# Attention's inner product and the down projection, merged into products of 256 columns for one sequence at a time

## The chip, the cores and the metric

The kernel runs on one core of a Trainium2 chip. The time is the device time of one execution in microseconds (us); lower is better. The engines go by the names of the profile: PE is TensorE (its matmuls; PEld its weight loads), DVE is VectorE, ACT is ScalarE, POOL is GpSimd, SP is SyncE, which issues nearly all DMAs. Every engine works through its own instructions in order and waits on semaphores that others raise.

## The reference

The input x has 32 sequences of 128 tokens with 512 features. Each sequence carries a mask type, an adapter number, an expert number and three scalars. Four stages are added to x, one after the other:

```python
# 1: pooled attention
attn_in = tanh(x @ W1 + b1)                 # 512 -> 128, shared weights
scores  = attn_in @ v                       # one number per token
p = softmax(where(mask[type], scores, -1e30))
x = x + (p @ x) / cnt
# 2: adapter, its weights chosen by sequence
z = relu(x @ Wd[a] + bd[a])                 # down projection, 512 -> 128
y = x + z @ Wu[a] + bu[a]                   # up projection, 128 -> 512
x = x + layernorm(y) * g[a] + b[a]
# 3: a five-point stencil with a reaction term
x = x + zX * lap_x(x) + zY * lap_y(x) + zR * x * (1 - x)
# 4: MLP with shared and expert columns
h = gelu(x @ W1m + b1m)                     # 512 -> 2048
x = x + concat(h @ W2, h @ We[e]) + biases  # 2048 -> 384 + 128
```

## The kernel before

The work goes in 16 pairs of sequences, 256 tokens each. A step p runs the MLP of pair p in 16 blocks t of 128 hidden features. Per block PE does a first product (`mlp_in`, L1098: 12 matmuls of 256 columns, into `h_ps`) and a second (`mlp_out`, L1131 and L1136: 6 of 512 columns, into `acc`). The first product of a block stands ahead of the second product of the block before it. Between these, step p does the front, that is stages 1 to 3, of the next pair s = p + 1 (`front_piece`, L1262). The table `STEADY` tells at which block each front piece of the pair's sequences j = 0 and 1 stands, and `LOADS` at which block SP asks for each adapter table. Steps 2 to 13 are one loop body (SP, ACT, DVE, POOL; PE's holds step 14 as well), so the orders are written out by hand and are the same in each step.

Most products are made of fp32 values split in two: ACT rounds a tile to its high part (`_hi`, fp32r), DVE subtracts it for the low part (`_lo`), and PE adds three products, hi by hi, hi by lo and lo by hi. For the MLP, ACT makes the gelu in `h_ps` (L573; from block 4 also `h_hi`, L571), DVE casts `h_hi` in blocks 0 to 3 (L829) and subtracts `h_lo` in all (L831). The second product waits for both. The next pair's expert weights are split two blocks at a time beside this, in every even block (L563 on ACT, L798 on DVE).

The front of a pair, for s from 3 on:
- Block 0: the inner product x @ W1, both sequences in one group (L1275, 12 matmuls of 256 columns; weights `l0_w1_hi/lo` stand still, x moves). x is split ahead of it from `xT_raw` into `scratch0` and `scratch1` (ACT L648, DVE L1066, one instruction each). ACT adds b1 and takes the tanh of it (`attention_in`, L580); the result has the 128 inner features on the partitions.
- Block 1: the score (L1154), one product of a matrix of v's copies, `vrep`, with that tanh. DVE adds the mask's penalties (`penalties`, L844 and L852: three passes for each sequence, with the tiles `after`, `before` and `ident`), takes the maximum (`nmax`, L868), and ACT the exponentials (L589). They need another function table than gelu, so ACT has two table loads a pair. DVE finishes the softmax in block 2 (`soft`, L883 to L889).
- Blocks 2 and 5: the down projections of x (`project`, L1164, 4 fp32 products of 128 columns, unsplit), which ACT copies to `th` (L602). The weights lie in `dw_sb`, one buffer for both.
- Blocks 4 to 9: turned softmax weights (L1170; ACT copies L607, L611), their product with the projection (L1175), the pooled x and the up projection (`split_product`, L1192 to L1196), the norm. The up weights lie in `uw_sb`, split by ACT L617 and DVE L803; x itself is split in blocks 1 and 3 (ACT L596, DVE L803).

POOL adds the residual of the pair that was finished last (`residual`, L525, L526) as soon as that pair's output has been stored. SP reads the adapter and expert numbers for a step into registers (L260) at its start, one load each, before it issues anything; then come the store (L335) in block 1, the expert loads (L322), and the rest by their block.

Of the kernel before, what the change touches and what calls it, by code (L numbers as in the profile page):

```python
# [5 lines left out]
F32 = mybir.dt.float32  # L6
# [7 lines left out]
P = 128  # L14
# [18 lines left out]
LOADS = dict(down=(3, 6), lnb=(6, 9), up=(6, 9), ub=(8, 10), gain=(9, 11), shift=(9, 11), xT=7, x=14)  # L33
# [19 lines left out]
MASK_OPS, LAP_OPS = 8, 12  # L53
VREP_OPS, TAB_OPS = 10, 20
# [22 lines left out]
def build(nc, x, xT, ids, kept_src, once_src, l0_w1, dw, uw, ub, lng, lnb,  # L77
          w1, w2, b2, we, be, out):
    with ExitStack() as ctx:
# [13 lines left out]
        shapes = dict(w1=[P, DC, HID], w2e=[P, HC, W2C], l0_w1=[P, DC, P])  # L93
        with ExitStack() as loaded:
            w1_raw, w2e_raw, l0_w1_raw = (loaded.enter_context(nc.sbuf_tensor(f"{n}_raw", shape, F32))
                                                  for n, shape in shapes.items())
        w1_lo, w2e_lo, l0_w1_lo = (sb(f"{n}_lo", shape, F32R) for n, shape in shapes.items())
        w1_hi, w2e_hi, l0_w1_hi = (sb(f"{n}_hi", shapes[n], F32R) for n in ("w1", "w2e", "l0_w1"))
# [18 lines left out]
        xT_hi, xT_lo = (a[:, :].rearrange("p (c n) -> p c n", c=DC) for a in scratch)  # L117
# [7 lines left out]
        dw_sb = sb("dw_sb", [P, DC, P])  # L125
        uw_sb = sb("uw_sb", [P, D])

        def adapter(k):

            spare = res[:, 0, :].rearrange("p (c n) -> p c n", c=DC)  # L130
            if isinstance(k, int) and k in (1, 3):
                return spare, (res[:, 1, :] if k == 1 else uw_sb[:, :])
            return dw_sb[:, :, :], uw_sb[:, :]
# [30 lines left out]
        before = sb("before", [P, P], BF16)  # L164

        kept = sb("kept", [P, HC + 2 + 3 * NSEQ])
# [11 lines left out]
        half = sb("half", [P, 1])  # L178
        unread = sb("unread", [P, 1])
        nmax = sb("nmax", [P, 2])  # L180
        esum = sb("esum", [P, 2])
        den = sb("den", [P, 2])
        rden = sb("rden", [P, 2])
        stats = sb("stats", [P, 2, 6])
        mv = sb("mv", [P, 2, 2])
        vpe = sb("vpe", [P, 2])
        rstd = sb("rstd", [P, 2])
# [49 lines left out]
        zT_done, z_made, up_done = sem("zT_done"), sem("z_made"), sem("up_done")  # L237
        xT_hi_made, xT_lo_made = sem("xT_hi_made"), sem("xT_lo_made")
# [19 lines left out]
        def _(sp):  # L258
# [25 lines left out]
            def load_down(e, j, k):  # L284
                sp.dma_start(adapter(k)[0], dw[bass.ds(e, 1)].rearrange("a (c p) n -> p (a c) n", p=P)).then_inc(dw_in[j], 16)

            def load_up(e, j, k):
                sp.dma_start(adapter(k)[1], uw[bass.ds(e, 1)].rearrange("a p n -> p (a n)")).then_inc(uw_in[j], 16)
# [48 lines left out]
            def load_front(t, s, j, e, at):  # L337

                k = 2 * s + j
                if t == LOADS["down"][at]:  # L340
                    sp.wait_ge(u_done, k)
                    load_down(e, j, k)
                load_rest(t, s, j, e, at)

            def load_rest(t, s, j, e, at):
# [4 lines left out]
                if t == LOADS["up"][at]:  # L350
                    if isinstance(s, int) and s + j <= SPLIT_FROM:
                        sp.wait_ge(up_done, k)
                    else:
                        sp.wait_ge(wide_lo_made[1 - j], 2 * (s + j - SPLIT_FROM))
                    load_up(e, j, k)
# [7 lines left out]
            def opening():  # L363
# [4 lines left out]
                sp.dma_start(kept[:, :], kept_src).then_inc(kept_in, 16)  # L368
# [29 lines left out]
                sp.wait_ge(up_done, 1)  # L398
# [12 lines left out]
            def step(p, front):  # L411
# [5 lines left out]
                if front:  # L417
                    es_next = [index(1, 2 * s + j) for j in range(2)]
                    e1 = index(0, 2 * s + 1)
                if more:  # L420
                    e2 = index(0, 2 * s + 2)
                for t in range(HC):
# [8 lines left out]
                    if front and t == 4:  # L431
                        load_expert_bias(es_next, s)
                    if front and not first:
                        load_front(t, s, 1, e1, 0)
                    if first:
# [27 lines left out]
        def _(pool):  # L463
# [7 lines left out]
            def masks():  # L471
                fill(ident[:, :], 0.0)
                fill(after[:, :], 0.0)
                fill(before[:, :], 0.0)
                fill(half[:, :], -0.5)
                fill(lap, 0.0)
                pool.memset(ones_row, 1.0).then_inc(ones_set, 1)
                pool.wait_ge(masks_made, 5)
                mark(ident[:, :], 1.0, 0, 1, -1, ALU.not_equal)
                mark(after[:, :], 1.0, 0, 1, -1, ALU.is_ge)  # L480
                mark(before[:, :], 1.0, 0, -1, 1, ALU.is_ge)
                mark(lap, 1.0, -1, 1, -1, ALU.not_equal)
                pool.wait_ge(masks_made, 9)
                mark(lap, 1.0, 1, 1, -1, ALU.not_equal)
                pool.wait_ge(masks_made, 10)
# [22 lines left out]
            def root(s, j):  # L508
                pool.wait_ge(vpe_made, 2 * s + j + 1)
                pool.tensor_tensor(rstd[:, j:j + 1], vpe[:, j:j + 1], half[:, :], ALU.pow).then_inc(rstd_made, 1)  # L510
# [39 lines left out]
        def _(act):  # L550
# [40 lines left out]

            def split_x(s, j):
# [20 lines left out]
            def split_up(s, j):  # L613
# [3 lines left out]
                act.copy(wide_hi[j], adapter(2 * s + j)[1]).then_inc(wide_hi_made[j], 1)  # L617
# [26 lines left out]
            def split_xT(s):  # L644

                act.wait_ge(x3_made, 2 * s)
                act.wait_ge(xT_in, 16 * s)
                act.copy(xT_hi, xT_v).then_inc(xT_hi_made, 1)  # L648

            def opening():  # L650
# [6 lines left out]
                act.wait_ge(masks_made, 4)  # L657
                act.activation(rden[:, 0:1], half[:, :], ACT.Tanh)
# [20 lines left out]
                act.activation(unread[:, :], half[:, :], ACT.Gelu)  # L679
# [8 lines left out]
            def step(p, front):  # L688
                s = p + 1
                more = front and not (isinstance(s, int) and s == NPAIR - 1)  # L690
                first = isinstance(p, int) and p == 0
                for t in range(HC):
# [3 lines left out]
                    if front and not first and t == 0:  # L696
# [682 lines left out]
```

## Time and profile before

| what | value |
|---|---|
| median of 3 runs | 874.82 us (874.39 to 876.92) |
| the profiled execution | 874.66 us |
| its span, first to last instruction | 872.8 us |
| PE busy | 866.5 us (99%) |
| DVE busy | 621.3 us (71%) |
| ACT busy | 464.2 us (53%) |
| POOL busy | 112.6 us (13%) |
| granted TensorE clock | 1.0 of full speed |

Busy time of an engine is the time in which one of its instructions runs. Matmuls overlap in the array, so the mean durations of single matmuls add up to more than the time that they take; what one costs in a run of them is the distance from start to start.

### The profile page before, as it was taken

To read this page: it belongs to the slowest core of one execution; us is meant where nothing else is said; L and a number is where in the kernel's file an instruction comes from. 1 tells how busy PE (TensorE), PEld (TensorE's weight loads), DVE (VectorE), ACT (ScalarE), POOL (GpSimd) and SP (SyncE) were. 2 spreads that over 40 slices of the span, in tenths; PEclk is the share of its full clock that TensorE was granted. 3 is DMA by queue.
4 is the path that set the end of the run, shared out by engine and by line. 5 is a ranking of instruction groups with operands and counts; after the bars stand their busy time and mean duration, and the time that the engine had idled before them with its cause. 6 is when DMAs were issued, how large, how long until landed. Compare 5 with 4: busy or idle time off the path is not lost.

```text
span 872.8 us, 18906 instructions
## 1 busy us (share of the span) xinstructions
PE 866.5 (99%) x5524; PEld 780.3 (89%) x5524; DVE 621.3 (71%) x1299; ACT 464.2 (53%) x990; POOL 112.6 (13%) x161
## 2 busy tenths in 40 slices
PE   9999999999999999999999999999999999999998
PEld 6888999999899999999999999999999999998997
DVE  6889577776867868687685777768778686776721
ACT  2865546455555654646555465555555546455432
POOL 4030111110111100111001111001111001110100
PEclk9999999999999999999999999999999999999999
DMA  8985453644636345363544536445363453633300
GB/s 283 332 280 169 120 153 115 171 132 126 161 108 198 103 139 157 115 191 103 148 145 128 161 113 167 135 126 150 112 198 101 140 164 111 186 107 109 100 2 24
DMA packets 145512, 126.21 MB, mean 145 GB/s; under 512 B 12552, under 2 KB 113544, under 8 KB 145486
## 3 DMA queue, kind: packets, MB, share of 16 engines
q1 hardware_dynamic: 144798, 125.61, 48.0%
q10 hardware_dynamic: 688, 0.30, 0.1%
q8 instruction: 11, 0.18, 0.1%
q14 instruction: 15, 0.12, 0.0%
HBM read 101.75 MB, written 8.39 MB: 126 GB/s over the span
## 4 chain that ended last, share of the span: by engine, by line
PE 98%; DVE 1%; ACT 0%; issue 0%; DVEq 0%; ACTq 0%
PE h_ps L1098 42%; PE acc L1131 27%; PE acc L1136 13%; PE turn L1164 3%; PE sc L1275 2%; PE sc L1154 1%; PE wide L1184 1%; PE sc L1175 1%; PE wide L1192 1%; PE turn L1192 1%; PE wide L1194 1%; PE turn L1194 1%; PE turn L1196 1%; PE wide L1196 1%; PE turn L1184 1%; PE small L1217 1%
## 5 line engine op out<-in xcount | busy, mean ns | idle before, releaser
L571 ACT ACTIVATE h_hi<-h_ps,kept 128x256 fp32r<-128x256 f32 x196 | 93.4, 476 | 293.7 <-PE h_ps L1098 293.7
L831 DVE TENSOR_TENSOR h_lo<-h_ps,h_hi 128x256 fp32r<-128x256 f32 x256 | 108.0, 422 | 173.7 <-ACT h_ps L573 171.7
L1131 PE MATMUL acc<-w2e_hi,h_hi 128*128 128x512 f32 x510 | 211.8, 415 | 0.0
L1131 PE MATMUL acc<-w2e_lo,h_hi 128*128 128x512 f32 x510 | 201.1, 394 | 0.0
L1098 PEld LDWEIGHTS h_ps<-x3T_hi,w_hi 128*128 128x128 f32 x1024 | 155.7, 189 | 19.9
L1098 PE MATMUL h_ps<-x3T_hi,w_lo 128*128 128x256 f32 x1024 | 164.5, 283 | 0.0
L1098 PE MATMUL h_ps<-x3T_lo,w_hi 128*128 128x256 f32 x1024 | 164.5, 283 | 0.0
L1098 PE MATMUL h_ps<-x3T_hi,w_hi 128*128 128x256 f32 x1024 | 163.1, 282 | 0.0
L1136 PE MATMUL acc<-w2e_hi,h_lo 128*128 128x512 f32 x510 | 158.4, 391 | 0.0
L573 ACT ACTIVATE h_ps<-h_ps,kept 128x256 f32<-128x256 f32 x256 | 114.7, 448 | 54.6 <-PE h_ps L1098 48.1
L1098 PEld LDWEIGHTS h_ps<-x3T_lo,w_hi 128*128 128x128 f32 x1024 | 141.0, 191 | 0.0
L1098 PEld LDWEIGHTS h_ps<-x3T_hi,w_lo 128*128 128x128 f32 x1024 | 140.7, 191 | 0.1
L1136 PEld LDWEIGHTS acc<-w2e_hi,h_lo 128*128 128x128 f32 x510 | 95.6, 188 | 22.6 <-DVE h_lo L831 0.6
L798 DVE TENSOR_TENSOR w2e_lo<-w2e_raw,w2e_hi 128x512 fp32r<-128x512 f32 x120 | 106.0, 884 | 6.3 <-ACT w2e_hi L563 6.2
L1131 PEld LDWEIGHTS acc<-w2e_lo,h_hi 128*128 128x128 f32 x510 | 96.6, 189 | 13.8 <-issue 0.7
L1131 PEld LDWEIGHTS acc<-w2e_hi,h_hi 128*128 128x128 f32 x510 | 96.4, 189 | 13.2 <-issue 0.7
L525 POOL TENSOR_TENSOR res<-x,b_sb 128x384 f32<-128x384 f32 x32 | 33.4, 1044 | 323.1 <-DMA out_x<-res 303.9
L563 ACT CAST w2e_hi<-w2e_raw 128x512 fp32r<-128x512 f32 x120 | 74.4, 621 | 0.0
L510 POOL TENSOR_TENSOR rstd<-vpe,half 128x1 f32<-128x1 f32 x32 | 18.8, 588 | 309.4 <-DVE vpe L921 309.4
L514 POOL TENSOR_TENSOR ya<-xt 128x510 f32<-128x510 f32 x31 | 32.2, 1037 | 82.8 <-DVE xt L935 82.8
L803 DVE TENSOR_TENSOR scratch<-xt,scratch 128x512 fp32r<-128x512 f32 x28 | 27.9, 998 | 20.4 <-ACT scratch L596 20.4
L829 DVE CAST h_hi<-h_ps 128x256 fp32r<-128x256 f32 x60 | 25.2, 420 | 10.2 <-ACT h_ps L573 10.2
(197 smaller groups left out, 1013.6 us busy)
## 6 DMA issues: line engine op xcount, KB each, us to landing
w2e_raw<-in_we SPq DMA_DIRECT2D x256, 128.0 KB, 2.2
scratch<-xt SPq DMA_DIRECT2D x60, 224.0 KB, 3.5
xt<-in_x SPq DMA_DIRECT2D x16, 512.0 KB, 3.6
out_x<-res SPq DMA_DIRECT2D x32, 256.0 KB, 2.1
lnb_sb<-in_lnb SPq DMA_DIRECT2D x31, 256.0 KB, 4.3
uw_sb<-in_uw SPq DMA_DIRECT2D x31, 256.0 KB, 4.6
lng_sb<-in_lng SPq DMA_DIRECT2D x31, 256.0 KB, 4.2
dw_sb<-in_dw SPq DMA_DIRECT2D x30, 256.0 KB, 3.5
```

Of the source, the lines that this page charges most:

```text
L514: pool.tensor_tensor(ya[:, j, 1:D - 1], xt[:, j, 0:D - 2], xt[:, j, 2:D], ALU.add).then_inc(nb_made, 1)
L525: pool.tensor_tensor(res[:, j, 0:SH], x3[:, j, 0:SH], b2_sb[:, :], ALU.add).then_inc(res_made, 1)
L563: act.copy(experts_of(w2e_hi, c), experts_of(w2e_raw, c)).then_inc(e_hi_made, 1)
L571: act.activation(h_hi[:, t % 2, :], h_slot(t), ACT.Gelu, bias=b1_sb[:, t:t + 1]).then_inc(hi_by_act, 1)
L573: act.activation(h_slot(t), h_slot(t), ACT.Gelu, bias=b1_sb[:, t:t + 1]).then_inc(gelu_made, 1)
L798: dve.tensor_tensor(experts_of(w2e_lo, c), experts_of(w2e_raw, c), experts_of(w2e_hi, c).bitcast(F32), ALU.subtract).then_inc(e_lo_made, 1)
L803: dve.tensor_tensor(wide_lo[j], source, wide_hi[j].bitcast(F32), ALU.subtract).then_inc(wide_lo_made[j], 1)
L831: dve.tensor_tensor(h_lo[:, t % 2, :], h_slot(t), h_hi[:, t % 2, :].bitcast(F32), ALU.subtract).then_inc(h_lo_made, 1)
L1098: last = pe.matmul(h_slot(t), w[:, c, t * P:(t + 1) * P], v[:, c, :], start=(c == 0 and i == 0), stop=(c == DC - 1 and i == 2))
L1131: pe.matmul(acc[j][:, :], h_hi[:, t % 2, j * P:(j + 1) * P], w[:, t, cols], start=(t == 0 and i == 0), stop=False)
L1136: last = pe.matmul(acc[j][:, :], h_lo[:, t % 2, j * P:(j + 1) * P], w2e_hi[:, t, cols], start=False, stop=(t == HC - 1))
L1164: last = pe.matmul(dst, xT_of(s)[:, c, j * P:(j + 1) * P], adapter(2 * s + j)[0][:, c, :], start=(c == 0), stop=(c == DC - 1))
```

## The change

From pair 3 on (`late`), the inner product and the down projection become one product of 256 columns, done for one sequence at a time. The weights lie side by side in one tile, `l0_dw` (`both_raw`, `both_hi`, `both_lo`; the printed order has it as `l_dw`): columns 0 to 127 hold the inner weights, columns 128 to 255 the down weights of the sequence in turn. Now x stands still and the weights move, so that tokens are on the partitions of the result `sc[:, 0, :]`. The table `LATE` places the two groups in blocks 0 and 3.

- The down weights need a split: ACT and DVE make that of sequence 0 in block 14 of the step before, that of sequence 1 in block 2. SP asks for sequence 1's down weights in block 0, ahead of the store and of all else in the step; it reads one register more for that.
- Bias and score are made with tokens on the partitions: ACT copies the projection (`keep_projected`), DVE adds a row of b1, ACT takes the tanh, DVE multiplies by a row of v and sums. PE turns that column, broadcast, into the row of scores (`late_score`). The rows come by two DMAs in step 1.
- Maximum, exponential and softmax are done by sequence: blocks 1 and 2, and blocks 4 and 5.
- The split of x has one instruction for each sequence. Sequence 1's x for the pooled product is split in block 4 in place of 3.
- The penalties need two passes in place of three, the tile `before` is gone, the up weights go to `ya[:, j]`, and small tiles share one buffer.

```diff
+LATE = dict(inner=(0, 3), scores=(1, 4), soft=(2, 5), split_x=(1, 4), down=2, down_next=14)
+LOADS = dict(down=(3, 6), lnb=(6, 9), up=(1, 3), ub=(8, 10), gain=(9, 11), shift=(9, 11), xT=7, x=14)
```

In the instructions of SP:

```diff
-                if t == LOADS["down"][at]:
+                if t == (0 if at == 0 and not (isinstance(s, int) and s < SPLIT_HID_FROM) else LOADS["down"][at]):
                     sp.wait_ge(u_done, k)
                     load_down(e, j, k)
...
+                    e0 = index(0, 2 * s)
                     e1 = index(0, 2 * s + 1)
...
+                        if t == LOADS["up"][j] and not (first and j == 0):
+                            sp.wait_ge(x3_made, 2 * s)
+                            load_up(e1 if j else e0, j, 2 * s + j)
```

Of ACT:

```diff
+            def split_down(s, j):
+                act.wait_ge(dw_in[j], 16 * (s + 1))
+                act.copy(dw_hi, dw_sb).then_inc(dw_hi_made, 1)
+
+            def keep_projected(s, j):
+                act.wait_ge(u_done, 2 * s + j + 1)
+                act.wait_ge(zT_done, 2 * s)
+                act.copy(th_of(j), sc[:, 0, P:2 * P]).then_inc(u_copied, 1)
+
+            def inner_tanh(s, j):
+                act.wait_ge(biased_made, 2 * (s - SPLIT_HID_FROM) + j + 1)
+                act.activation(sc[:, 0, 0:P], sc[:, 0, 0:P], ACT.Tanh).then_inc(tanh_made, 1)
...
                     hidden(p, t)
+                    for j in range(2 if front and late else 0):
+                        if t == LATE["inner"][j]:
+                            keep_projected(s, j)
+                            inner_tanh(s, j)
+                        if t == LATE["scores"][j]:
+                            exponential(s, j)
+                    if front and late and t == LATE["down"]:
+                        split_down(s, 1)
```

Of DVE:

```diff
+            def weigh(s, j):
+                n = 2 * (s - SPLIT_HID_FROM) + j + 1
+                dve.wait_ge(tanh_made, n)
+                dve.tensor_tensor(sc[:, 0, 0:P], sc[:, 0, 0:P], vrep[:, :], ALU.mult).then_inc(weighed_made, 1)
+                dve.wait_ge(weighed_made, n)
+                dve.wait_ge(sc_done, 2 * s - 3 + j)
+                dve.tensor_reduce(score_of[:, j:j + 1], sc[:, 0, 0:P], AX.X, ALU.add).then_inc(summed_made, 1)
...
+                    if front and late and t == LATE["scores"][0]:
+                        late_scores(s, 0)
+                    if front and late and t == LATE["soft"][0]:
+                        late_soft(s, 0)
+                    if front and late and t == LATE["down"]:
+                        split_down(s, 1)
```

Of PE:

```diff
+            def inner_and_project(s, j):
+
+                n = 2 * (s - SPLIT_HID_FROM) + j + 1
+                pe.wait_ge(l0_lo_made, 1)
+                pe.wait_ge(xT_lo_made, n)
+                pe.wait_ge(dw_lo_made, n)
+                if j == 1:
+                    pe.wait_ge(u_copied, 2 * s + 1)
+                    pe.wait_ge(ms_made, 2 * s - 4)
+                for c in range(DC):
+                    for i, (v, w) in enumerate(((xT_hi, both_hi), (xT_hi, both_lo), (xT_lo, both_hi))):
+                        last = pe.matmul(sc[:, 0, :], v[j][:, c, :], w[:, c, :], start=(c == 0 and i == 0),
+                                         stop=(c == DC - 1 and i == 2))
+                last.then_inc(u_done, 1)
+
+            def late_score(s, j):
+
+                pe.wait_ge(summed_made, 2 * (s - SPLIT_HID_FROM) + j + 1)
+                pe.wait_ge(u_copied, 2 * s + j + 1)
+                pe.transpose(sc[:, 1, j * P:(j + 1) * P], score_of[:, j:j + 1].to_broadcast([P, P]),
+                             ident[:, :]).then_inc(sc_done, 1)
```

PE, in the loop, from the end of block 2's first product: before, the first down projection follows at once.

```order
L1098 MATMUL h_ps<-x3T_lo,w_hi 128x256 x4
L1283 REGISTER_ALU
L1284 REGISTER_ALU [waits dw_in0]
L1164 MATMUL turn<-dw_sb,xT_raw 128x128 [waits x3T_lo_made,u_copied,xT_in]
L1164 MATMUL turn<-dw_sb,xT_raw 128x128 x3
L1110 REGISTER_ALU
L1131 MATMUL acc<-w2e_hi,h_hi 128x512 [waits hi_by_dve]
```

After the change, at the end of block 1's second product and through block 3's first product:

```order
L1193 MATMUL h_ps<-x3T_hi,w_hi 128x256 [waits h_lo_made]
L1193 MATMUL h_ps<-x3T_hi,w_hi 128x256 x3
L1193 MATMUL h_ps<-x3T_hi,w_lo 128x256 x4
L1193 MATMUL h_ps<-x3T_lo,w_hi 128x256 x4
L1361 REGISTER_ALU [waits l0_lo_made]
L1365 REGISTER_ALU [waits u_copied,dw_lo_made,xT_lo_made]
L1368 MATMUL sc<-l_dw_hi,scratch 128x256 [waits ms_made]
L1368 MATMUL sc<-l_dw_lo,scratch 128x256
L1368 MATMUL sc<-l_dw_hi,scratch 128x256 x2
L1368 MATMUL sc<-l_dw_lo,scratch 128x256
```

The second merged group now stands behind block 3's first product and waits for `dw_lo_made`; block 2's second product stands behind the group.

ACT, in the loop, from block 1's gelu to block 2's. Before:

```order
L589 ACT_TABLE_LOAD
L589 ACTIVATE prob,esum<-prob,nmax 128x128 [waits nmax_made]
L589 ACTIVATE prob,esum<-prob,nmax 128x128
L594 REGISTER_ALU
L595 REGISTER_ALU [waits x_in]
L596 CAST scratch<-xt 128x512 [waits x3_made]
L567 REGISTER_ALU
L573 ACT_TABLE_LOAD
L573 ACTIVATE h_ps<-h_ps,kept 128x256 [waits h_done]
```

With the change:

```order
L615 ACT_TABLE_LOAD
L615 ACTIVATE prob,kept<-prob,kept 128x128 [waits nmax_made]
L620 ISA
L621 REGISTER_ALU [waits x_in]
L622 CAST scratch<-xt 128x512 [waits x3_made]
L575 REGISTER_ALU
L581 ACT_TABLE_LOAD
L581 ACTIVATE h_ps<-h_ps,kept 128x256 [waits h_done]
L602 CAST l_dw_hi<-l_dw_raw 128x4x128 [waits dw_in1]
```

There is one exponential in place of two, and the last row, the cast of the second sequence's down weights, is new behind block 2's gelu.

DVE, in the loop, block 2 (its cast, its subtraction, the softmax). Before:

```order
L829 CAST h_hi<-h_ps 128x256 [waits out_done,gelu_made]
L830 REGISTER_ALU
L831 TENSOR_TENSOR h_lo<-h_ps,h_hi 128x256 [waits hi_by_dve]
L882 REGISTER_ALU
L883 REGISTER_ALU [waits exp_made]
L883 TENSOR_TENSOR den<-esum,cnt 128x2
L884 REGISTER_ALU
L886 RECIPROCAL rden<-den 128x2 [waits soft_made,den_made]
L889 SCALAR_TENSOR_TENSOR prob<-prob,rden,ident 128x128 [waits rden_made]
L889 SCALAR_TENSOR_TENSOR prob<-prob,rden,ident 128x128
L797 REGISTER_ALU
L798 TENSOR_TENSOR w2e_lo<-w2e_raw,w2e_hi 128x2x2x128 [waits e_hi_made]
```

With the change:

```order
L869 CAST h_hi<-h_ps 128x256 [waits out_done,gelu_made]
L870 REGISTER_ALU
L871 TENSOR_TENSOR h_lo<-h_ps,h_hi 128x256 [waits hi_by_dve]
L904 REGISTER_ALU [waits exp_made]
L904 TENSOR_TENSOR kept<-kept,cnt 128x1
L905 REGISTER_ALU
L906 RECIPROCAL few<-kept 128x1 [waits den_made]
L908 SCALAR_TENSOR_TENSOR prob<-prob,few,ident 128x128 [waits rden_made]
L876 REGISTER_ALU
L877 TENSOR_TENSOR l_dw_lo<-l_dw_raw,l_dw_hi 128x4x128 [waits dw_hi_made]
L837 REGISTER_ALU
L838 TENSOR_TENSOR w2e_lo<-w2e_raw,w2e_hi 128x2x2x128 [waits e_hi_made]
```

The low part of the second sequence's down weights is made behind the softmax of sequence 0 and ahead of the expert weights.

## Rows read from the trace of the kernel before

**Rows 1.** The page, part 4: shares of the chain that ended last.
```profile
PE 98%; DVE 1%; ACT 0%; issue 0%; DVEq 0%; ACTq 0%
```

**Rows 2.** Stretches of one pair: each engine's busy us (instructions), clock, DMA.
```profile
400.89:454.01 53.12, 53.12 (x346) 48.38 (x345) 38.72 (x82) 28.72 (x62) 6.44 (x8) 1.00 0.48 141
```

**Rows 3.** The chain, 400 to 418 us: start us, us, engine, tile, line.
```profile
400.89 1.48 PE sc L1275 x12
402.38 1.44 PE h_ps L1098 x12
403.82 0.43 PE sc L1154 x2
404.25 0.92 PE acc L1131 x4
...
405.63 1.42 PE h_ps L1098 x12
407.06 0.89 PE turn L1164 x8
...
413.60 0.11 PE small L1170
```

**Rows 4.** Timeline of DVE, 388 to 416 us: start us, us, instruction [idle before].
```profile
398.79 0.69 DVE L967 TENSOR_TENSOR x3T_lo<-wide,x3T_hi 128x512 fp32r<-128x512 f32 x1 [0.47 <-ACT x3T_hi L642]
...
403.08 0.67 DVE L852 SCALAR_TENSOR_TENSOR prob<-before,cp,prob 128x128 f32<-128x128 bf16 x2
...
404.19 0.68 DVE L798 TENSOR_TENSOR w2e_lo<-w2e_raw,w2e_hi 128x512 fp32r<-128x512 f32 x1
...
405.59 0.41 DVE L864 TENSOR_TENSOR prob<-sc,prob 128x256 f32<-128x256 f32 x1
406.03 0.42 DVE L868 TENSOR_REDUCE nmax<-prob 128x2 f32<-128x256 f32 x1
```

**Rows 5.** Timeline of ACT, 388 to 416 us.
```profile
406.49 0.40 ACT L589 ACTIVATE prob<-prob,nmax 128x128 f32<-128x128 f32 x1 [0.89 <-DVE nmax L868]
...
407.28 0.60 ACT L596 CAST scratch<-xt 128x512 fp32r<-128x512 f32 x1
407.90 1.28 ACT L573 ACT_TABLE_LOAD   x1
409.19 0.45 ACT L573 ACTIVATE h_ps<-h_ps,kept 128x256 f32<-128x256 f32 x1
409.57 0.27 ACT L602 COPY th<-turn 128x128 f32<-128x128 f32 x1
```

**Rows 6.** Timeline of DVE, 388 to 416 us, block 2 and the softmax.
```profile
409.68 0.42 DVE L829 CAST h_hi<-h_ps 128x256 fp32r<-128x256 f32 x1 [0.39 <-ACT h_ps L573]
410.13 0.42 DVE L831 TENSOR_TENSOR h_lo<-h_ps,h_hi 128x256 fp32r<-128x256 f32 x1
...
410.86 0.61 DVE L889 SCALAR_TENSOR_TENSOR prob<-prob,rden,ident 128x128 f32<-128x128 f32 x2
```

**Rows 7.** Timelines of POOL (from 400 us) and DVE, where both work.
```profile
406.35 1.00 POOL L525 TENSOR_TENSOR res<-x,b_sb 128x384 f32<-128x384 f32 x1 [20.61 <-DMA out_x<-res]
407.31 0.46 POOL L526 TENSOR_TENSOR res<-x,be_sb 128x128 f32<-128x128 f32 x1
...
408.70 0.91 POOL L526 TENSOR_TENSOR res<-x,be_sb 128x128 f32<-128x128 f32 x1
...
407.91 1.38 DVE L803 TENSOR_TENSOR scratch<-xt,scratch 128x512 fp32r<-128x512 f32 x1 [1.46 <-ACT scratch L596]
...
431.54 1.53 DVE L798 TENSOR_TENSOR w2e_lo<-w2e_raw,w2e_hi 128x512 fp32r<-128x512 f32 x1
```

**Rows 8.** Timeline of SP, 394 to 420 us; landing of dw_sb's loads.
```profile
397.57 0.93 SPq L322 DMA_DIRECT2D w2e_raw<-in_we  x2
403.28 1.00 SPq L335 DMA_DIRECT2D out_x<-res  x2
...
DMA to landing us min/median/max: 2.7/3.5/5.9
```

More of the change, by code:

```diff
@@ L177, in build @@
         cnt = sb("cnt", [P, NSEQ])
[L178 to L187, printed above, removed]
+        nmax, esum, den = (kept_and[:, HC + 2 + 3 * NSEQ + 2 * i:HC + 2 + 3 * NSEQ + 2 * (i + 1)] for i in range(3))
+        few = sb("few", [P, 24])
+        half, unread, rden, score_of = few[:, 0:1], few[:, 1:2], few[:, 2:4], few[:, 4:6]
+        vpe = rstd = few[:, 6:8]
+        mv = few[:, 8:12].rearrange("p (j n) -> p j n", j=2)
+        stats = few[:, 12:24].rearrange("p (j n) -> p j n", j=2)
+        b1_row = sb("b1_row", [P, P])
         acc = [psum("acc0", [P, D]), psum("acc1", [P, D])]
@@ L677, in opening @@
                 exponentials(1)
-                act.activation(unread[:, :], half[:, :], ACT.Gelu)
+                act.activation(unread, half, ACT.Gelu)
                 split_turned(0, 0)
@@ L724, in step @@
                             split_experts_hi(p + ahead, c)
+                    if more and not first and t == LATE["down_next"]:
+                        split_down(s + 1, 0)
                 if front:
@@ L1014, in step @@
                 first = isinstance(p, int) and p == 0
+                late = not (isinstance(s, int) and s < SPLIT_HID_FROM)
                 for t in range(HC):
@@ L1017, in step @@
                         add_residual(p - 1)
+                    if front and late and t == LATE["soft"][1]:
+                        late_soft(s, 1)
                     if isinstance(p, int) and p == SPLIT_HID_FROM - 2 and t == SPLIT_L0_AT:
@@ L1031, in step @@
                         k = 2 * s + j
-                        if t == STEADY["split_x"][j] and not first:
+                        if t == (LATE if late else STEADY)["split_x"][j] and not first:
                             split_wide_lo(xt[:, j, :], j, 2 * (s - SPLIT_FROM) + 1)
@@ L1061, in step @@
                             split_experts_lo(p + ahead, c)
+                    if more and not first and t == LATE["down_next"]:
+                        split_down(s + 1, 0)
                 for j in range(2 if front else 0):
                     split_turned(s, j)
-                if more and not first:
-                    dve.wait_ge(xT_hi_made, p)
-                    dve.tensor_tensor(xT_lo, xT_v, xT_hi.bitcast(F32), ALU.subtract).then_inc(xT_lo_made, 1)
+                for j in range(2 if more and not first else 0):
+                    dve.wait_ge(xT_hi_made, 2 * p - 1 + j)
+                    dve.tensor_tensor(xT_lo[j], xT_v[:, :, j * P:(j + 1) * P], xT_hi[j].bitcast(F32),
+                                      ALU.subtract).then_inc(xT_lo_made, 1)
             opening()
@@ L1266, in front_piece @@
                     pe.wait_ge(z_made, 2 * s)
                     need(pe, side_lo_made[1], 2 * (s - SPLIT_FROM))
[L1268 removed]
+                    if late:
+                        inner_and_project(s, 0)
+                    else:
                         plain_hid(s)
[L1270 to L1277 removed]
@@ L1278, in front_piece @@
-                if t == 1 and not (isinstance(p, int) and p == 0):
+                if t == 1 and not late and not (isinstance(p, int) and p == 0):
                     score(s)
+                if late and t == LATE["inner"][1]:
+                    inner_and_project(s, 1)
+                if late and t == LATE["scores"][1]:
+                    late_score(s, 1)
                 for j in range(2):
                     k = 2 * s + j
-                    if t == STEADY["u"][j] and not (isinstance(p, int) and p == 0):
+                    if t == STEADY["u"][j] and not late and not (isinstance(p, int) and p == 0):
@@ L1320, in step @@
                         mlp_out(p, t - 1)
+                    if front and t == LATE["scores"][0] and not (isinstance(s, int) and s < SPLIT_HID_FROM):
+                        late_score(s, 0)
                     if front and t == HC - 1:
```

190 lines of the change are left out of this document (110 added, 80 removed).

## The prediction

> **What bounds the kernel now.** I read the chain that ended last first: TensorE (PE) carries 98% of it [rows 1]. Then the stretches. In a steady pair of 53.12 us PE is busy for all of it, VectorE (DVE) for 38.72 us and ScalarE (ACT) for 28.72 us, at full clock [rows 2]. So each microsecond of PE work counts, and a wait of PE counts whole. Third, the chain in order of time [rows 3]: it shows what each PE piece costs in the pipeline. Its steps are start to start, where the durations of single matmuls overlap. I call the start of a pair's inner product T, here 400.89 us, and write all times after it. PE then does block 1's first product (1.44), the score (0.43), block 0's second product (1.38, from 404.25 to 405.63), block 2's first product (1.43) and the down projection of the first sequence (0.89).
>
> The change is timed against the profiled execution, 874.66 us around a span of 872.8. The median of the three runs is 874.82. A difference of 0.3% (2.6 us) is about what a measurement of this kernel can tell from none.
>
> **PE work.** It is changed in 13 pairs, s = 3 to 15; pairs 0 to 2 keep their products. Removed per pair: the inner product (1.49, by the distance of the first two rows), the score (0.43) and two projections (2 x 0.89), 3.70 us [rows 3]. Added: two merged groups of 12 products of 256 columns. The removed inner product has that count and shape, so each is 1.49. The score becomes two transposes of the form that costs 0.11 [rows 3]. That is 3.20 us. PE gains 0.50 us a pair, 6.5 us in all, if nothing waits.
>
> **Where PE comes to the second group.** It stands behind block 3's first product. With the new order PE gets there at T + 1.49 (first group) + 1.44 (block 1) + 1.38 (second product of block 0) + 0.11 (score) + 1.43 (block 2) + 1.38 (second product of block 1) + 1.44 (block 3) = T + 8.67. Before, no large front product stood there, and the projections read unsplit down weights: no ACT and no DVE step lay between their load and PE. Now PE waits there for dw_lo_made, the second sequence's down weights split by ACT, then DVE.
>
> **When those weights are split.** ACT's copy is ordered behind the gelu of block 2, that behind a table load, that behind the exponential of sequence 0, and that behind DVE's nmax.
> - nmax before: T + 5.56 (406.03 + 0.42) [rows 4]. DVE has no gap from 398.79 to there. In that run the change takes out the `before` pass (two instructions of 128 columns, 0.67, so about 0.3 for one). It replaces the pair-wide add and maximum (0.41 and 0.42) by two of 128 columns. It adds a bias add, a product and a sum of 128 columns, and cuts the split of x in two (my allowance, 0.1 to 0.2). The sum, -0.6 - 0.2 + 0.8 + 0.1, is +0.1: nmax at T + 5.6. The two ACT steps between (copy and tanh of 128 columns, up to 0.4 each as the exponential) run beside four penalty passes of DVE.
> - ACT [rows 5]: exponential, then the x cast starts 0.39 later, the table load 0.62 after that, the gelu 1.29 after that, and its successor 0.38 behind. From T + 5.65 that is 6.04, 6.66, 7.95 and 8.33. A cast of 128x512 takes 0.60, so dw_hi is made at T + 8.93.
> - DVE is in order too: block 2's cast (0.45 to the next), its subtraction and the softmax's first steps (0.73 to the last step), and that step (0.61 for two, about 0.27 until the next can start) [rows 6]. From the gelu's end at T + 8.43 it starts dw_lo at T + 9.88; a subtraction of 512 columns takes 0.68 [rows 4]: T + 10.56.
>
> So PE stands still from T + 8.67 to about T + 10.59: **1.9 us** in each of the 13 pairs. Behind the wait stand block 2's second product and all of the rest; DVE and ACT then catch up, but PE had no idle time to lend.
>
> **GpSimd beside it.** The residual of the pair before (four POOL instructions, 3.3 us from 406.35 [rows 7]) now falls later. SP sits still between the last expert load's end, 398.50, and the store at 403.28, with six register loads between: 0.80 each. The change has seven, then the down load (issued at 404.1, half a microsecond), then the store: 404.6 [rows 8]. POOL follows some 3.1 us behind the store: it runs from about T + 6.8 or later to T + 10.1 or later, over the softmax and dw_lo. The rows show what that costs: a DVE subtraction of two SBUF operands beside POOL took 1.38 and 1.53 where 0.68 is usual, and a small POOL step 0.91 for 0.46 [rows 7]. The extra is 0 if they miss each other, 0.70 or 0.85 if dw_lo meets one long POOL instruction, and 1.2 if the softmax meets one as well (my sum of 0.70 and 0.46). I take 0.6, as dw_lo starts near the POOL work's end: a stall of **2.5 us**.
>
> The Trainium skill (SBUF — State Buffer, Terms) has DVE and GpSimd take a shared port pair exclusively, so that the loser "fully blocks". The two prolonged subtractions agree. By the rule the two small softmax steps on SBUF data would be held too, and the stall would be near 3.1 us, within the range below.
>
> **Costed at nothing, and their cover.**
> - First group: its down weights are split at block 14 (0.60 on ACT, 0.68 on DVE). ACT is busy for little over half of a pair; DVE takes it up in the gap of 0.47 us before its last x3 split [rows 4], 0.1 to 0.2 left, which the allowance above holds. PE asks for them 2 us and more later.
> - The first score: DVE ends the penalties near T + 3.1, and its product and sum of 128 columns (0.3 each) near T + 3.7; PE comes at T + 4.31. Cover 0.6. The second has about 1.0.
> - The second sequence's down load: issued near T + 3.2, with the median landing of 3.5 it is in at T + 6.7; ACT asks at T + 8.3. Cover 1.6 [rows 8].
> - A second pair of table loads (1.28 each) at blocks 4 and 5. From the end of block 4's first product: two gelus of some 0.5 (0.45 in rows 5), load 1.28, exponential 0.39, then the weights' copies (0.27 each, [rows 5]), made by 3.0; PE needs them at 3.04. That cover is 0.1 to 0.2. Block 5's gelu comes at 5.8, its product is due at 6.8. Where this cover goes, PE waits a few tenths more a pair, up to 4 us in all.
> - Up weights go to `ya`, asked for at blocks 1 and 3, used from block 5; the penalties lose two passes; b1 and v rows are loaded once. The opening loses two GpSimd passes and has one DVE step more, within +-0.5 us.
>
> On the table loads the Trainium skill speaks against the change (ScalarE: Activation LUTs, What ACT_TABLE_LOAD costs): a switch is about 2.66 us, 1.28 of load and 1.38 of drain. Here the gelu follows 1.29 after the load's start, so the trace does not show the drain. By the page's figure, as an estimate, the new switches at blocks 4 and 5 would cost PE about 1.7 us more a pair, near 22 us in all (rival 3).
>
> **Sum.** Per pair -0.50 + 2.5 = +2.0; 13 pairs, +26.0. 874.82 + 26.0 = 900.8 us, a pair of 55.1.
>
> **Rivals.**
> 1. *Faster: the split is ready when PE comes.* The place is the same wait. It decides at 0.50 us of stall a pair: dw_lo made by T + 9.2, with all of it gone 874.82 - 6.5 = 868.3 us. For it: DVE idles 1.46 us before its split of x [rows 7], so the work fits in by amount. Against: even with DVE free, ACT's cast ends at T + 8.93, behind the table load, and dw_lo at T + 9.65; that would still leave a stall of 1.0 and +6 us. Chance 0.09; 0.04 for a time within 0.3%.
> 2. *The down load is the late one.* DVE starts dw_lo at T + 9.88 in any case, so ACT may begin as late as T + 9.2: it decides when the load lands over 6.0 us after T + 3.2. At 8 us (my bound, a third above the longest) dw_lo is made at T + 12.5, a stall of 3.8: 13 x 3.3 = +43, 918 us. For it: SP's register loads stand ahead, the stores beside it. Against: the longest of 30 such loads took 5.9, the median 3.5 [rows 8]. Chance 0.06.
> 3. *A second stall at blocks 5 and 6.* With the thin cover gone, 0.3 a pair, 905 us, inside my range. If a switch costs ACT its 1.28 once more behind the load's row, the copies miss by 1.2 and block 5's gelu by 0.4 more: 13 x 1.6 = 21 more, 922 us. Against: the gelu in the rows comes at once. Chance of the latter 0.04.
> 4. *PE's clock falls behind the wait.* The row of the pair shows 1.00 (2.4 GHz) [rows 2], as all others do, so none gives a price; PE is at work on both sides of the wait. At half the clock a whole block of 2.8 us would cost 2.8 more a pair: 937 us. Chance 0.02.
> 5. *The change does not do what it says.* The order has the two groups on PE in every pair of the loop; I give it nothing.
>
> The forecast (a stall of 1.6 to 3.2 us a pair, 889 to 910 us) has 0.75. The range, 887 to 911, is that with 1 to 2 us of margin for the opening and for the thin cover: 1.9 alone gives 893, a shorter softmax and nmax 0.3 earlier 889, and 3.2 gives 910. Faster 0.09, same 0.04, slower 0.87.
>
> **What would show it.** PE idle of about 2.5 us ahead of the second group in each of 13 pairs, released by DVE's dw_lo; the pair's period near 55.1; the groups 1.49 each; four table loads a pair at 1.28; POOL's residual from about T + 7. It is wrong if PE's idle time there is under 0.5, if the releaser is another, or if the period is below 53.1.

## The result, and the profile after

The changed kernel takes 927.8 us (median; 925.18 to 929.0), against 875.51 us for the kernel before on the same chip: a ratio of 1.059 with a 95% interval of 1.056 to 1.062. I had forecast 900.8 us and a range up to 911. The direction was right; the size is twice the forecast, +52 us for +26.

The chain that ended last, page of the changed kernel, part 4. It answers to [rows 1]:

```profile
PE 92%; issue 5%; ACT 1%; DMA 1%; DVE 1%; SPq 0%; DVEq 0%
```

PE fell from 98% to 92%. "issue" is the new part. Two lines of PE's waits in the changed kernel (who waited for whom, us in total, times, longest) say where; the second is in the opening:

```profile
PE sc L1368 <- issue: 37.4, 13, 3.3
...
PE wide L1305 <- DMA xT_raw<-in_ub: 1.4, 1, 1.4
```

L1368 is the merged group. PE stood still ahead of it 13 times, once a pair, 2.88 us on average (2.24 to 3.28). The page names no releaser; the timeline of one pair does. The first group of this pair starts at 425.93 in the chain of work, so T is 425.93 here. Its DVE, ACT and POOL rows (start us, us, instruction), cut to block 1's end and block 2:

```profile
431.47 0.29 DVE L899 TENSOR_REDUCE kept<-prob 128x1 f32<-128x128 f32 x1
...
432.19 0.60 ACT L622 CAST scratch<-xt 128x512 fp32r<-128x512 f32 x1
...
432.81 1.28 ACT L581 ACT_TABLE_LOAD   x1
...
434.11 0.45 ACT L581 ACTIVATE h_ps<-h_ps,kept 128x256 f32<-128x256 f32 x1
...
434.48 0.61 ACT L602 CAST l_dw_hi<-l_dw_raw 128x512 fp32r<-128x512 f32 x1
...
435.05 0.42 DVE L871 TENSOR_TENSOR h_lo<-h_ps,h_hi 128x256 fp32r<-128x256 f32 x1
435.07 0.99 POOL L533 TENSOR_TENSOR res<-x,b_sb 128x384 f32<-128x384 f32 x1
...
435.39 0.69 DVE L904 TENSOR_TENSOR kept<-kept,cnt 128x1 f32<-128x1 f32 x1
...
436.58 0.68 DVE L877 TENSOR_TENSOR l_dw_lo<-l_dw_raw,l_dw_hi 128x512 fp32r<-128x512 f32 x1
```

The ledger of the prediction can be read off: nmax at T + 5.83 (I had 5.6), the table load at 6.88 (6.66), the gelu at 8.18 (7.95), ACT's cast done at 9.16 (8.93), dw_lo started at T + 10.65 (9.88) and done at 11.33; PE's group starts 0.20 behind that, at T + 11.53. DVE's first softmax step, one column wide, took 0.69 us beside a POOL instruction; where POOL is absent it takes 0.15 (below).

What PE did next is in the chain of the same pair:

```profile
431.74 0.93 PE acc L1226 x4
433.13 1.43 PE h_ps L1193 x12
434.56 2.90 issue
437.46 2.44 PE sc L1368 x12
439.90 1.71 PE acc L1226 x4
```

PE came at T + 8.63 (I had 8.67) and waited 2.90 us. But then the same work was slower: the group took 2.44 us where the first had taken 1.44, and four second-product matmuls 1.71 where they take 0.93. The stretches of one microsecond tell why. The number behind the brackets is the granted clock:

```profile
434.50:437.40 2.90, 0.06 (x1) 0.00 (x0) 2.71 (x7) 1.45 (x4) 1.97 (x4) 1.00 0.67 193
437.46:438.00 0.54, 0.54 (x4) 0.54 (x5) 0.54 (x2) 0.00 (x0) 0.00 (x0) 1.00 0.13 33
438.00:439.00 1.00, 1.00 (x7) 1.00 (x6) 0.63 (x2) 0.00 (x0) 0.00 (x0) 0.53 0.42 76
439.00:440.00 1.00, 1.00 (x6) 1.00 (x5) 0.00 (x0) 0.07 (x1) 0.00 (x0) 0.50 0.15 37
440.00:441.00 1.00, 1.00 (x4) 0.71 (x4) 0.44 (x2) 0.46 (x2) 0.00 (x0) 0.50 0.00 0
441.00:442.00 1.00, 1.00 (x5) 0.82 (x4) 0.45 (x2) 0.00 (x0) 0.00 (x0) 0.76 0.00 0
442.00:443.00 1.00, 1.00 (x11) 1.00 (x10) 0.00 (x0) 0.00 (x0) 0.00 (x0) 1.00 0.00 0
```

The clock fell to 0.50 (1.2 GHz) some 0.6 us after PE was back at work and stayed there to about 441.5. Two periods, from first group to first group, that answer to [rows 2]:

```profile
540.89:596.71 55.82, 53.00 (x343) 47.85 (x342) 41.44 (x93) 32.40 (x68) 5.97 (x8) 1.00 0.44 134
596.71:654.07 57.36, 54.55 (x343) 49.16 (x342) 41.44 (x93) 32.40 (x68) 5.96 (x8) 0.97 0.43 130
```

Of the twelve periods seven are like the second (57.4 to 57.5 us, clock 0.97), four like the first (55.8 to 56.1, clock 1.00), and the first of all is 59.2 us at 0.94: eight long ones. The length of the wait does not tell them apart: 2.81 us stood ahead of the second group in both of the periods shown. The 54.4 us by which the span grew (872.8 to 927.2) split up so:

| part | us | from |
|---|---|---|
| PE's work, 13 pairs | -4.8 | a period without the wait is 52.75 us (score moved, below), 53.12 before |
| the wait at the second group | +37.4 | 13 waits |
| the group's slow start behind a wait | +3.0 | 12 times, 1.69 for 1.44 us, in the short periods at full clock too |
| half clock behind it | +13.8 | twelve periods, 684.98 us, less 12 x 52.75, their waits of 35.2 and the 3.0 |
| the opening and pairs 0 to 2 | +4.65 | first group of pair 3 at 139.95 us, 135.30 before |

The remaining 0.4 us I can't assign. The opening's part begins with the wait for the up bias rows (1.4 us, the second row of waits above), and the clock falls behind that too, though a run below shows the same fall without that wait. The stretches:

```profile
12.00:16.00 4.00, 2.98 (x10) 1.14 (x8) 1.81 (x4) 1.31 (x4) 0.00 (x0) 1.00 0.94 333
16.00:20.00 4.00, 3.67 (x6) 1.09 (x6) 2.31 (x6) 0.00 (x0) 0.57 (x1) 0.78 0.99 312
20.00:24.00 4.00, 4.00 (x9) 2.84 (x9) 1.84 (x6) 0.00 (x0) 0.55 (x1) 0.50 1.05 333
```

### The profile page after: what moved, and what is told of

It is laid out like the page before. It is cut to its first block, busy times and chain, and to the rows that moved or that the text cites. A ratio compares the mean times of both kernels' runs of the same rounds, so it can differ in the third digit from the quotient of the medians.

```text
span 927.2 us, 19127 instructions
## 1 busy us (share of the span) xinstructions
PE 881.6 (95%) x5472; PEld 785.5 (85%) x5472; DVE 658.8 (71%) x1437; ACT 512.1 (55%) x1068; POOL 108.6 (12%) x159
## 4 chain that ended last, share of the span: by engine, by line
PE 92%; issue 5%; ACT 1%; DMA 1%; DVE 1%; SPq 0%; DVEq 0%
PE h_ps L1193 39%; PE acc L1226 26%; PE acc L1231 13%; PE sc L1368 5%; PE sc L1270 1%; PE wide L1279 1%; PE wide L1287 1%; PE turn L1287 1%; PE turn L1289 1%; PE wide L1291 1%; PE wide L1289 1%; PE turn L1291 1%; PE turn L1279 1%; DMA xT_raw<-in_ub 1%; ACT w2e_hi L567 1%
## 5 line engine op out<-in xcount | busy, mean ns | idle before, releaser
L1226 PE MATMUL acc<-w2e_lo,h_hi 128*128 128x512 f32 x510 | 204.9, 402 | 0.0
L1193 PE MATMUL h_ps<-x3T_hi,w_hi 128*128 128x256 f32 x1024 | 165.1, 284 | 0.0
L1226 PEld LDWEIGHTS acc<-w2e_lo,h_hi 128*128 128x128 f32 x510 | 98.9, 194 | 14.4 <-issue 0.7
L1226 PEld LDWEIGHTS acc<-w2e_hi,h_hi 128*128 128x128 f32 x510 | 98.7, 194 | 13.8 <-issue 0.7
L1368 PE MATMUL sc<-l_dw_hi,scratch 128*128 128x256 f32 x208 | 48.0, 312 | 37.4 <-issue 37.4
L533 POOL TENSOR_TENSOR res<-x,b_sb 128x384 f32<-128x384 f32 x32 | 34.1, 1066 | 349.5 <-DMA out_x<-res 334.5
L1368 PEld LDWEIGHTS sc<-l_dw_hi,scratch 128*128 128x128 f32 x208 | 38.1, 212 | 39.9 <-issue 39.9
L518 POOL TENSOR_TENSOR few<-few 128x1 f32<-128x1 f32 x32 | 18.8, 586 | 337.9 <-DVE few L995 337.9
```

The costliest lines, as they stand in the source:

```text
L518: pool.tensor_tensor(rstd[:, j:j + 1], vpe[:, j:j + 1], half, ALU.pow).then_inc(rstd_made, 1)
L533: pool.tensor_tensor(res[:, j, 0:SH], x3[:, j, 0:SH], b2_sb[:, :], ALU.add).then_inc(res_made, 1)
L1193: last = pe.matmul(h_slot(t), w[:, c, t * P:(t + 1) * P], v[:, c, :], start=(c == 0 and i == 0), stop=(c == DC - 1 and i == 2))
L1226: pe.matmul(acc[j][:, :], h_hi[:, t % 2, j * P:(j + 1) * P], w[:, t, cols], start=(t == 0 and i == 0), stop=False)
L1368: last = pe.matmul(sc[:, 0, :], v[j][:, c, :], w[:, c, :], start=(c == 0 and i == 0), stop=(c == DC - 1 and i == 2))
```

## The experiments

The theory after the result has two parts. The wait: the second down split stands behind the gelu table on ACT, behind the softmax on DVE, and behind POOL's residual. The clock: idle time of PE brings the half clock, which costs more than the part of the wait that I had mis-sized. The rivals are a late load, a slower form of the merged products, and a clock that falls for another reason than the idle time.

**The split one block earlier.** ACT and DVE, the same two lines moved:

```diff
                         if t == (LATE if late else STEADY)["split_x"][j] and not first:
                             split_x(s, j)
+                            if late and j == 0:
+                                split_down(s, 1)
...
-                    if front and late and t == LATE["down"]:
-                        split_down(s, 1)
```

> The changed kernel with one thing moved: ACT and DVE split the second sequence's down weights in block 1, behind the split of sequence 0's x and ahead of the load of the gelu table, in place of block 2. Theory (the split behind gelu's table load and the softmax is the whole wait, and the half clock follows from the wait): the weights are made near T + 8.2, PE comes at T + 8.63, so neither the wait of 2.9 us nor the stretches at half clock remain; the period of a pair is 52.5 to 52.8 us in place of 55.8 to 57.5, the time 868 to 873 us. Rival (the load from memory is the late one): DVE and ACT then wait for it, the wait stays at 2 us or more, over 895 us. Rival (the merged products are slower or the clock falls for another reason): the wait goes, the half clock stays, near 890 us.

Measured: 885.54 us, a ratio to before of 1.011 (1.008 to 1.013), so 42 us came back for a step that took no work away. The second group starts 8.62 to 8.63 us after the first in ten of thirteen pairs, which is PE's own pace, and the clock stays at 1.00 in the steady pairs. The order of ACT and DVE was the wait; the load was in time, and the products are not slow of themselves. But the period is 53.74, not 52.5 to 52.8, and the time is 12 us above the 868 to 873 expected. The waits of this run name what took the place:

```profile
PE sc L1376 <- DVE few L891: 9.8, 11, 1.3
...
PE sc L1368 <- issue: 1.0, 2, 0.6
PE wide L1305 <- DMA xT_raw<-in_ub: 0.9, 1, 0.9
```

L1376 turns the scores of the second sequence; L891 is their sum, 0.9 us late in eleven pairs. The cover of "about 1.0" that I had given the second score had rested on the wait: it let DVE finish block 2 and block 3's cast and subtraction first. DVE's row for the bias of the second sequence shows it. In the changed kernel DVE stood idle ahead of it, until ACT had copied the group's result:

```profile
440.23 0.30 DVE L883 TENSOR_TENSOR sc<-sc,b_row 128x128 f32<-128x128 f32 x1 [1.57 <-ACT th L607]
```

In this run it follows block 3's subtraction at once:

```profile
366.70 0.42 DVE L871 TENSOR_TENSOR h_lo<-h_ps,h_hi 128x256 fp32r<-128x256 f32 x1
367.05 0.29 DVE L883 TENSOR_TENSOR sc<-sc,b_row 128x128 f32<-128x128 f32 x1
```

This part of the expectation failed. POOL and DVE also meet in this run, now over the splits of x and of the down weights (1.18 and 0.94 us where 0.69 and 0.68 are usual). The rows are of the last pair, one of the two in which PE still waited for the group (0.36 us):

```profile
790.83 1.01 POOL L533 TENSOR_TENSOR res<-x,b_sb 128x384 f32<-128x384 f32 x1 [21.53 <-DMA out_x<-res]
...
791.20 1.18 DVE L843 TENSOR_TENSOR scratch<-xt,scratch 128x512 fp32r<-128x512 f32 x1 [1.07 <-ACT scratch L622]
...
791.79 0.91 POOL L534 TENSOR_TENSOR res<-x,be_sb 128x128 f32<-128x128 f32 x1
...
792.31 0.94 DVE L877 TENSOR_TENSOR l_dw_lo<-l_dw_raw,l_dw_hi 128x512 fp32r<-128x512 f32 x1
...
792.67 1.45 POOL L533 TENSOR_TENSOR res<-x,b_sb 128x384 f32<-128x384 f32 x1
```

**PE kept at work in the wait.**

```diff
                 if late and t == LATE["inner"][1]:
+                    keep_busy(ident[:, :], 11)
                     inner_and_project(s, 1)
```

> The changed kernel with 11 more products of 128 columns (ident by ident, into the unused tile small), ahead of the second merged group, so that PE works through 2.4 of the 2.9 us that it stood still. Nothing else is altered and the products' result is not read. Theory (idle PE is what brings the half clock): the second group starts at the same time after T (11.5 us), but the granted clock stays at 1.0 in the steady pairs, and the 1.6 to 2 us that eight of twelve periods lose after the wait come back; period 55.5 us, the time 908 to 912 us. Rival (the half clock comes from the form or data of the merged products, or from the load on the chip): clock as before, 927 us or more.

Measured: 912.99 us, 15 us below the changed kernel and 1 us above the range expected. By the chain, the group comes 11.5 to 11.65 us after the first in eleven pairs, as without the added work (11.4 to 11.7); the clock is 1.00 in every steady stretch. The period is 55.9 to 56.0 us (56.5 for the first), 0.5 above what I expected, since PE's remaining wait and the group's start (1.69 for 12 products in place of 1.44) come on top. The chain behind the added products (L1312):

```profile
424.73 2.46 PE small L1312 x22
427.19 0.44 issue
427.63 1.69 PE sc L1368 x12
429.32 0.93 PE acc L1226 x4
```

The group takes 1.69 and the second product 0.93, where 2.44 and 1.71 stood behind the idle wait. The same wait in time, filled with products that nobody reads, keeps the clock. That is the test of idle time as the cause in the steady pairs, with the same merged products and the same data ahead and behind. Not all of the gain is the steady pairs': this run's first group of pair 3 starts at 135.7, so its opening is not late. Of the 17.1 us between the two profiled spans (927.2 and 910.1), 12.8 are in the twelve periods and 4.3 in the opening.

**POOL held back.**

```diff
                 pool.wait_ge(x3_made, 2 * (p + 1))
+                if not (isinstance(p, int) and (p + 1 < SPLIT_HID_FROM or p == NPAIR - 1)):
+                    pool.wait_ge(dw_lo_made, 2 * (p + 1 - SPLIT_HID_FROM) + 2)
```

POOL's step 1 is also written out ahead of its loop, as the wait begins with step 2.

> The changed kernel with POOL's residual held until the second sequence's down weights are split, in the 13 late pairs. Theory (DVE and POOL exclude each other for operations on two SBUF tensors, also small ones): the softmax's first step, den, takes 0.15 us again in place of 0.69, so the wait shrinks from 2.9 to 2.35 us a pair; 7 us less by the wait alone, and with the clock 913 to 921 us. Rival (den was late for another reason): 927 us, den still near 0.7.

Measured: 913.65 us. DVE's rows in block 2, with POOL out of the way:

```profile
426.50 0.43 DVE L874 TENSOR_TENSOR h_lo<-h_ps,h_hi 128x256 fp32r<-128x256 f32 x1
426.84 0.15 DVE L907 TENSOR_TENSOR kept<-kept,cnt 128x1 f32<-128x1 f32 x1
...
427.49 0.69 DVE L880 TENSOR_TENSOR l_dw_lo<-l_dw_raw,l_dw_hi 128x512 fp32r<-128x512 f32 x1
```

The one-column step takes 0.15 again, dw_lo starts 0.5 us earlier after T, and the 13 waits sum to 30.5 us in place of 37.4. As expected. Of its twelve periods six are 56.9 to 57.0 us and six 55.3 to 55.4. The clock fell in half of them, and waits of 2.35 and 2.36 us stood in long and in short ones alike.

**DVE's split ahead of the softmax.**

```diff
+                    if front and late and t == LATE["down"]:
+                        split_down(s, 1)
                     if front and late and t == LATE["soft"][0]:
                         late_soft(s, 0)
-                    if front and late and t == LATE["down"]:
-                        split_down(s, 1)
```

> The changed kernel with one swap in DVE's block 2: the down weights' low part ahead of sequence 0's softmax. ACT's part stays behind the gelu table. Theory (two engines' orders add up: ACT's cast ends at T + 9.16, DVE's softmax and POOL's lock add the rest to 11.33): the low part is made at T + 9.9 if POOL leaves it free, at T + 10.3 to 10.9 if it meets POOL's instruction; the wait is 1.3 to 2.2 us in place of 2.9, the half clock is rarer or gone, the period 53.9 to 55.5 us, the time 888 to 908 us. Rival (ACT's cast alone sets it): the wait stays at 2.9 us, 925 us or more.

Measured: 910.74 us, 3 us above the range expected. The 13 waits sum to 28.7 us, 2.2 each, and dw_lo meets POOL itself:

```profile
426.15 0.42 DVE L871 TENSOR_TENSOR h_lo<-h_ps,h_hi 128x256 fp32r<-128x256 f32 x1
426.50 1.21 DVE L877 TENSOR_TENSOR l_dw_lo<-l_dw_raw,l_dw_hi 128x512 fp32r<-128x512 f32 x1
```

It took 1.21 us while POOL's L533 ran from 426.16 for 0.99. Eight of twelve periods are 55.2 to 55.4 us, four 56.8 to 57.1. The half clock is rarer than in the change, as expected, but not gone. So DVE's place is worth 0.7 us of the wait. Of the 2.2 us left, 0.5 is POOL's (1.21 for 0.68). The rest comes through the gelu, which stands behind the table load: ACT's cast (425.59, 0.61 us) and DVE's block 2 both follow it, and this run does not part the two. The merged work is the same in all of these runs; what differs is who stands behind whom.

**The opening's wait filled.** The split in block 1, and six products of `ident` ahead of the opening's wait for the up bias rows:

```diff
                     pe.wait_ge(ones_set, 1)
+                    if j == 0:
+                        keep_busy(ident[:, :], 6)
```

> As the split in block 1, and with 6 products of 128 columns (ident by ident, result not read) ahead of PE's wait for the up bias rows in the opening, 1.3 us of work in a wait of 1.35. Theory (the 4.65 us that the changed kernel is late at pair 3's first group is that wait and the half clock from 17 to 25 us that follows): the clock stays at 1.0 in the opening, pair 3's first group starts at 136 to 137 us in place of 139.95, and the time is some 3 us below the split in block 1 alone: 865 to 869 us. Rival (the opening is late for other reasons): no difference from the split in block 1.

Measured: 884.69 us against 885.54 without them, no difference that these runs tell apart. The range of 865 to 869 failed by 16 us: it was built on the time expected of the split in block 1, which missed because of the second score, and the 3 us of gain are not there. In the profiled execution pair 3's first group started at 136.3 by the timeline and the clock stayed at 1.00 in the opening; in the profiled execution without the six products at 138.7, with the wait of 0.9 us in the rows above and a clock of 0.50 from 20 to 24 us.

**The second score later.** With the split in block 1, the turning of the second sequence's scores goes behind block 3's second product:

```diff
-                if late and t == LATE["scores"][1]:
-                    late_score(s, 1)
...
                     if front and t == LATE["scores"][0] and not (isinstance(s, int) and s < SPLIT_HID_FROM):
                         late_score(s, 0)
+                    if front and t == LATE["scores"][1] and not (isinstance(s, int) and s < SPLIT_HID_FROM):
+                        late_score(s, 1)
```

> The split in block 1, and the second sequence's score is turned behind block 3's second product, 1.39 us later on PE, in place of ahead of it. Theory (what is left of the period, 53.74 against 52.57 us of work, is PE's wait of 0.9 us for the second score's sum, which DVE makes behind block 3's cast): the wait goes and nothing new takes its place, period 52.7 to 52.9 us, the time 872 to 876 us, depending on the opening. Rival (the exponential is now late for block 5's gelu or for the turned weights): the wait comes back there, period 53.5 us or more, 883 us or more.

Measured: 872.19 us (872.03 to 872.78), against 875.55 for before: a ratio of 0.996 (0.995 to 0.997). The period is 52.74 to 52.77 us in eleven of twelve (53.45 in the first), and the chain runs from the first group to the second without a wait:

```profile
400.74 1.44 PE sc L1368 x12
402.18 1.44 PE h_ps L1193 x12
403.62 0.93 PE acc L1226 x4
404.55 0.46 PE acc L1231 x2
405.01 0.11 PE sc L1376
405.12 1.43 PE h_ps L1193 x12
```

This is the version that beats both kernels: 3.4 us (0.4%) below before, 56 below the change as it was made, with the same products.

The opening of this run speaks against idle time as the only cause of a half clock. PE did not wait for the up bias rows here, and no wait above 1.0 us stands in it, but the clock fell, at 18.0 us, in the same stretch of the opening:

```profile
16.00:20.00 4.00, 4.00 (x9) 2.12 (x9) 3.60 (x11) 0.00 (x0) 0.71 (x2) 0.74 1.05 330
```

By its records PE was busy for all of these 4 us, and for the 4 us before them, in which the clock was 1.00. What brought the clock down there stays open.

**Both together.**

> The same with the 6 products in the opening's wait. Theory: the period as in the kernel without them, 52.7 to 52.9 us, pair 3's first group at 136.3 us; 13 pairs at 0.3 less than before (4 us) against 1 us more in the opening, the time 870 to 873 us, a little faster than before or within 0.3% of it. Rival: no gain by the opening's products, time equal to the run without them.

Measured: 873.4 us, a ratio of 0.997 (0.996 to 0.998). The steady period is the same 52.74 to 52.77, but the six products gained nothing: the time is 1.2 us above the run without them, the clock of this profiled execution was 0.57 from 20 to 24 us all the same, and pair 3's first group started at 138.0, not 136.3. The rival stands for the opening.

The waits ahead of the second group, and how often the period behind was one of the long ones:

| kernel | wait in a pair, us | long periods of 12 | median us |
|---|---|---|---|
| the change | 2.9 | 8 | 927.8 |
| POOL held back | 2.35 | 6 | 913.65 |
| split ahead of the softmax | 2.2 | 4 | 910.74 |
| the change, wait filled to 0.5 | 0.5 | 0 | 912.99 |
| split in block 1 (0.9 at the second score) | 0 in eleven pairs | 0 | 885.54 |
| split in block 1, score later | 0 in twelve pairs | 0 | 872.19 |

In the steady pairs the half clock came only behind waits of 2.2 us and more, and more often behind the longer ones; none was tried between 1.3 and 2.2 us. Which of the periods it takes, with waits that are alike, stays open.

## Why the prediction was wrong in size

- *PE's work, -0.50 a pair.* A period without waits is 52.75 us, so -0.37. A merged group costs 1.44, 0.05 less than priced, and the scores 0.11 as priced; that alone would be -0.60, so the rest of the pair is a little longer, for which I have no row.
- *PE comes at T + 8.67.* Right: 8.63.
- *The split's chain, 1.9 us of wait.* Right in its place and order, too small: 2.35, the wait with POOL held back. Each step came 0.2 us late from nmax on (5.83 for 5.6), which carries through, and PE's group starts 0.20 behind dw_lo, where I had 0.03. The group's start behind a wait, 0.25 us more than 1.44, I had put at nothing.
- *POOL beside it, +0.6.* Near in size, by luck: 0.53, the 2.88 of the change less the 2.35 with POOL held back. I had taken 0.6 for a dw_lo that meets POOL in part, and in the pair shown it did not (0.68 us, its usual time). The one-column softmax step was held in its place, 0.54 us, to the end of POOL's instruction. The Trainium skill (SBUF — State Buffer, Terms) has the loser of the shared port pair block for the full instruction, and this row agrees. My 3.1 us by that rule counted a dw_lo that meets POOL as well, so that it lies nearer to 2.9 than my 2.5 is luck too.
- *The clock stays at 1.00 (rival 4, chance 0.02).* This is the step that failed, and the largest of the terms: 13.8 us in the steady pairs, put at nothing. With the wait filled and the clock kept, the same kernel took 913.0 in place of 927.8 us. I reasoned that PE works on both sides of the wait and that no row before showed a fall. But in the kernel before PE had no idle time of that size in any pair, so its rows could not show one. The fall came in 8 of 12 periods; a long period is 1.6 us above a short one (57.45 and 55.85), not the 2.8 of rival 4, and the first of all 3.4 us, part of it a longer wait. Of the Trainium skill's pages, TensorE: Matmul & The Clock Gate (Part 1, What's actually happening) states that the half rate is the default and that activity releases it; the stretches above agree with 0.50 and 1.00. The 0.02 had no row behind it: no pair of the kernel before could speak for or against it.
- *The opening, within 0.5 us.* Missed in the profiled execution: pair 3's first group is 4.65 us late. PE waited 1.4 us for a DMA there and the clock fell, but the clock also fell in the openings of the last two versions, where PE had no such wait. So that wait is not shown to be the cause. It differs from run to run: pair 3's first group started at 135.7 to 139.95 us in the changed kernel and its seven variants, though only two had changed their opening on purpose. What sets it stays open.
- *Costed at nothing.* The first group, the first score, the load, and the second pair of table loads held: none of them has a wait of PE. The cover of the second score (1.0) was borrowed from the wait, and went with it. On the table loads the trace did not bear out a drain: the gelu stands 1.30 behind the load's start, as before.
- *The sum.* With the wait at 2.88 and the period's work at 52.75 it would have been 13 x 2.51 = +33. The half clock (13.8), the opening (4.65) and the group's start (3.0) are the other 21 us of the profiled span.

## What to carry to other kernels

Where TensorE is busy for all of the time, a wait can cost more than its length: price the half clock that can follow it as well, and look for it in the stretches behind the wait, not in the wait. Before merging products, write down what each operand now needs ahead of it on the other engines (a split, a cast, a table), and place that ahead of the last table load or softmax, not behind it. A cover that was worked out beside a wait is gone when the wait is mended: look at the waits again after each step.

## What the runs showed of the hardware that I had not expected

A DVE instruction of one column (128x1, two SBUF inputs) took 0.69 us beside POOL and 0.15 without it. After PE had been idle for 2.2 to 2.9 us once in some 55 us, and at work for all the rest, the clock fell to 0.50 in 4 to 8 periods of 12, and only after PE had started again (in the pair shown at 438.0, and it was back at about 441.5). 2.4 us of products that nobody reads, in a wait of 2.9 us, kept it at 1.00. In the opening of the kernel with the later score it fell though PE had been busy for the 6 us before; what brought that is not shown.
